# Ordering the edges of a graph layer by two levels of matrix products ahead of the edge stage

## The chip, the cores and the metric

One core of one Trainium2 chip runs the whole program. The metric is device time of one execution in microseconds (us). The engines are TensorE (PE in the profile, its weight loads PEld), VectorE (DVE), ScalarE (ACT), GpSimd (POOL) and the queue of SyncE (SP); a "q" behind an engine's name stands for its sequencer, which issues DMAs.

## What is computed

A residual graph layer over 50,000 nodes of 256 values, with 50,000 edges (`dst` ascending) of two relations:

```python
h = jnp.maximum(_layernorm(x, axis=-1), 0.0)
S = feat[src]                                  # feat is h
msgs = where(rel == r, relu(relu(S @ W[r].T + b[r]) @ W[r].T + b[r]))   # r = 0, 1
agg = jax.ops.segment_sum(msgs, dst, num_segments=n_nodes)
gates = agg @ W_ih.T + b_ih + b_hh             # then an LSTM cell without state
...                                            # and a three-layer MLP on each node
x = x + result
```

## The kernel before, in words

The program has three stretches, one after another.

**Head.** Edges have to be sorted so that the 256 edges of a "pair" (two tiles of 128) share a relation. SP loads `src`, `dst` and `rel` into `edge_i` as 125 rows by 400 columns (four blocks of 100 columns), then the weights, then zeroes `agg` in DRAM with 24 DMAs of `zeros` (L466), two in flight, 11 of them ahead of the edge stage and the others between its first steps. DVE works out a slot for every edge by running sums (L754 to L799). The sorting itself is `hot_batch` and `place`: for a batch of four columns DVE builds one-hot matrices (which tile, which lane; L821, L826, L829), ACT multiplies the third part of an edge's numbers in (L626), and four matmuls (L1042) add the edges' numbers into their slots in one PSUM bank. The moving operand of such a matmul is `hot_tile[:, q, :, :, c]`: 300 columns of f16, four elements (8 bytes) apart. `copy_block` and `decode_block` (L632, L837 to L846) turn a block's bank into `src_slot` and `dst_slot`. Block 0 is sorted in the head, 25 batches; blocks 1 to 3 (75 batches) are sorted within steps 8 to 32, 56 to 80 and 104 to 128 of the edge stage. The weights are transposed and split into f16 parts (L1034, L618, L805) before block 0 is placed.

**Edge stage.** 200 pairs in a software pipeline of steps (`run_steps`, unrolled by 8, six loops). For a pair: SP loads its indices (`src_ring`, L490); POOL gathers its 256 rows of `x` with two indirect DMAs (L589); DVE and ACT normalise (L925, L676); PE transposes into bank `B_T` (L1089), which it may not do before DVE has read the pair before out of it (`wait_from(pe, s_ready, k.n)`); two matmul layers (L1105, L1121). Two pairs make a quad: rows with the same `dst` are summed by matmuls (L1138), ACT copies to `summed` (L647), and POOL adds four tiles into `agg` with four indirect DMAs (L577). A quad's scatter waits until the quad before has landed; the first waits for all of the zeroing (L570). The POOL queue's order is: at every odd step four scatters of quad (step - 5)/2, then four gathers for pairs step + 7 and step + 8; so 24 gathers, of 12 pairs, go ahead of the first scatter.

**Node stage.** 98 units of 512 nodes; gates and MLP (L1170 to L1200). The change does not touch it.

Of the kernel before, what the change touches and what calls it, by code (L numbers as in the profile page):

```python
# [37 lines left out]
BLOCKS = 4  # L38
ROWS = 125
COLS = EDGES // BLOCKS // ROWS  # L40
PAIR = 2 * P

BLOCK_PAIRS = (ROWS * COLS + 2 * (PAIR - 1)) // PAIR
BLOCK_TILES = 2 * BLOCK_PAIRS
BLOCK_SLOTS = BLOCK_PAIRS * PAIR
PAIRS = BLOCKS * BLOCK_PAIRS
# [10 lines left out]
BATCH = 4  # L57
BATCHES = COLS // BATCH
HOT_SLOTS = 4


PLACE_FROM = [None, 8, 56, 104]
DECODE_AT = [None, 32, 80, 128]
assert all(DECODE_AT[b] - PLACE_FROM[b] == BATCHES - 1 for b in range(1, BLOCKS))

# [10 lines left out]
ZERO_EARLY = 11  # L76
# [15 lines left out]
class At:  # L92


    def __init__(self, j, u, unroll, near=0):
        self.j, self.u, self.unroll, self.near = j, u, unroll, near

    def __add__(self, off):
        return At(self.j, self.u + off, self.unroll, self.near)

    def __sub__(self, off):
        return At(self.j, self.u - off, self.unroll, self.near)
# [21 lines left out]

    def batch(self):

        for b in range(1, BLOCKS):
            first = self.near + self.u
            if PLACE_FROM[b] <= first < PLACE_FROM[b] + BATCHES:
                return b, self.n - PLACE_FROM[b] + b * BATCHES, (first - PLACE_FROM[b] + b * BATCHES) % HOT_SLOTS  # L130
        return None
# [17 lines left out]
def run_steps(eng, first, loops, last, unroll, step):  # L149

    n = first
    for lo, hi in loops:
        while n < lo:
            step(At(0, n, unroll))
            n += 1
        with eng.Fori(lo // unroll, hi // unroll) as j:
            for u in range(unroll):
                step(At(j, u, unroll, lo))
        n = hi
    while n < last:  # L160
        step(At(0, n, unroll))
        n += 1


def build(nc, x, src, dst, rel, w_rel, b_rel, w_ih, b_ih, b_hh, w1, b1, w2, b2, w3, b3, out):
    ctx = ExitStack()
    with ctx:
# [17 lines left out]
        ones = sb("ones", [P, P])  # L185
# [4 lines left out]
        pair_start = sb("pair_start", [1, BLOCKS, BLOCK_PAIRS])  # L190
# [21 lines left out]
        b3_all = sb("b3_all", [P, D])  # L212

# [26 lines left out]
        prep_ctx = ExitStack()  # L240

        def tmp(name, shape, dt=F32):
            return prep_ctx.enter_context(nc.sbuf_tensor(name, shape, dt))

        upper = tmp("upper", [P, P])
        zeros = tmp("zeros", [P, ZERO_W])
        edge_i = tmp("edge_i", [ROWS, 3, BLOCKS, COLS], I32)
        rel_f = tmp("rel_f", [ROWS, BLOCKS, COLS])
        is_rel = tmp("is_rel", [ROWS, 2, BLOCKS, COLS])
        cum = tmp("cum", [ROWS, 2, BLOCKS, COLS])  # L250
        row_total = tmp("row_total", [ROWS, 2 * BLOCKS])
        prefix = tmp("prefix", [P, 4 * BLOCKS])
        slot_a = tmp("slot_a", [ROWS, BLOCKS, COLS])
        slot_b = tmp("slot_b", [ROWS, BLOCKS, COLS])
        slot_i = tmp("slot_i", [ROWS, BLOCKS, COLS], I32)
        tile_i = tmp("tile_i", [ROWS, BLOCKS, COLS], I32)
        tile16 = tmp("tile16", [ROWS, BLOCKS * COLS], F16)
        lane16 = tmp("lane16", [ROWS, BLOCKS * COLS], F16)
        parts_i = tmp("parts_i", [ROWS, PARTS, BLOCKS * COLS], I32)
        mixed_i = tmp("mixed_i", [ROWS, 2, BLOCKS * COLS], I32)  # L260
        dst_1 = tmp("dst_1", [ROWS, BLOCKS * COLS], I32)
        parts16 = tmp("parts16", [ROWS, PARTS - 1, BLOCKS * COLS], F16)
        last_part = tmp("last_part", [ROWS, BLOCKS * COLS])

        iota16 = tmp("iota16", [ROWS, P, BATCH], F16)
        hot_lane = tmp("hot_lane", [ROWS, HOT_SLOTS, P, BATCH], F16)
        hot_is = tmp("hot_is", [ROWS, HOT_SLOTS, BLOCK_TILES, BATCH], F16)
        hot_tile = tmp("hot_tile", [ROWS, HOT_SLOTS, PARTS, BLOCK_TILES, BATCH], F16)
        placed = tmp("placed", [P, PARTS, BLOCKS * BLOCK_TILES], I32)
        src_rest = tmp("src_rest", [P, BLOCKS * BLOCK_TILES], I32)  # L270
        dst_high = tmp("dst_high", [P, BLOCKS * BLOCK_TILES], I32)
        dst_plus = tmp("dst_plus", [P, BLOCKS * BLOCK_TILES])
        dst_mark = tmp("dst_mark", [P, BLOCKS * BLOCK_TILES])
        dst_row_sb = tmp("dst_row_sb", [BLOCK_TILES, BLOCKS, P])
        rel_nat = tmp("rel_nat", [P, NUM_REL, KH, D])
        ih_nat = tmp("ih_nat", [P, CHUNKS, D])
        w1_nat = tmp("w1_nat", [P, D])
        w2_nat = tmp("w2_nat", [P, RH])
        w3_nat = tmp("w3_nat", [P, KH, RH])
        brel_row = tmp("brel_row", [2, NUM_REL * D])  # L280
        brel_hi = tmp("brel_hi", [2, NUM_REL * D], F16)
        prep_ctx.close()


        agg_in = sb("agg_in", [P, 2, UT, D])
        row_hi = sb("row_hi", [P, 2, UT, D], F16)
        row_lo = sb("row_lo", [P, 2, UT, D], F16)
        a_hi = sb("a_hi", [P, 2, UT, KH, P], F16)
        a_lo = sb("a_lo", [P, 2, UT, KH, P], F16)
        g_i = sb("g_i", [P, 2, UNIT])  # L290
        g_g = sb("g_g", [P, 2, UNIT])
        g_o = sb("g_o", [P, 2, UNIT])
        cell = sb("cell", [P, 2, UNIT])
        tcell = sb("tcell", [P, 2, UNIT])
        hn = sb("hn", [P, 2, UNIT])
        hn_hi = sb("hn_hi", [P, 2, KH, UNIT], F16)
        hn_lo = sb("hn_lo", [P, 2, KH, UNIT], F16)
        x1 = sb("x1", [P, UNIT])
        x1_hi = sb("x1_hi", [P, UNIT], F16)
        x1_lo = sb("x1_lo", [P, UNIT], F16)  # L300
        x2 = sb("x2", [P, UNIT])
        x2_hi = sb("x2_hi", [P, UNIT], F16)
        x2_lo = sb("x2_lo", [P, UNIT], F16)
        y = sb("y", [P, Y_SLOTS, UT, D])


# [4 lines left out]
        agg_zeroed = [sem(f"agg_zeroed{i}") for i in range(2)]  # L311
        prep = sem("prep")
        totals_ready = sem("totals_ready")
        prefix_ready = sem("prefix_ready")
        prefix_read = sem("prefix_read")
        hot_is_ready = sem("hot_is_ready")
        iota_ready = sem("iota_ready")
        hot_ready = sem("hot_ready")
        hot_last_ready = sem("hot_last_ready")
        hot_used = sem("hot_used")  # L320
        block_placed = sem("block_placed")
        block_out = sem("block_out")
        pair_rel_ready = sem("pair_rel_ready")
        src_slots_ready = sem("src_slots_ready")
# [4 lines left out]
        bank_cleared = sem("bank_cleared")  # L329
# [89 lines left out]
        B_T, B_P, B_H, B_M, B_G = (bank[0], bank[1], bank[2:4], bank[4:6], bank[6:8])  # L419
# [3 lines left out]
        EDGE_RUN = dict(loops=((16, 32), (40, 56), (56, 80), (88, 104), (104, 128), (136, PAIRS - 16)), unroll=8)  # L423
# [5 lines left out]

        ROWS_COL = PARTS * BLOCK_TILES  # L430
        assert ROWS_COL + P <= 512

# [10 lines left out]
        def _(sp):  # L443
            for i, t in enumerate((src, dst, rel)):
                sp.dma_start(edge_i[:, i, :, :], t.rearrange("(b p c) -> p b c", b=BLOCKS, c=COLS)).then_inc(edges_in, 16)
            for r in range(NUM_REL):
                sp.dma_start(rel_nat[:, r, :, :], w_rel[r, :, :].rearrange("(c p) i -> p c i", p=P)).then_inc(weights_in, 16)
            for c in range(CHUNKS // KH):

                row = CHUNK_ROWS[c]  # L450
                sp.dma_start(ih_nat[:, c::CHUNKS // KH, :],
                             w_ih[row:row + D, :].rearrange("(h p) i -> p h i", p=P)).then_inc(weights_in, 16)
            sp.dma_start(w1_nat[:, :], w1).then_inc(weights_in, 16)
            sp.dma_start(w2_nat[:, :], w2).then_inc(weights_in, 16)
            sp.dma_start(w3_nat[:, :, :], w3.rearrange("(c p) i -> p c i", p=P)).then_inc(weights_in, 16)
# [6 lines left out]
            def zero_piece(i):  # L462

                if i >= 2:
                    sp.wait_ge(agg_zeroed[i % 2], 16 * (i // 2))
                sp.dma_start(agg_z[:, i * per:(i + 1) * per, :],  # L466
                             zeros[:, :].unsqueeze(1).to_broadcast([P, per, ZERO_W])).then_inc(agg_zeroed[i % 2], 16)

            def store_rows(b):
                sp.wait_ge(dst_row_ready, b + 1)  # L470
                sp.dma_start(dst_rows[b * BLOCK_TILES:(b + 1) * BLOCK_TILES, :],
                             dst_row_sb[:, b, :]).then_inc(dst_rows_stored, 16)
# [770 lines left out]
```

## Time and profile before

| | us |
|---|---|
| median of 3 runs | 2547.61 |
| lowest, highest | 2544.59, 2547.79 |
| profiled execution, its own time | 2545.99 |
| span of that execution, first to last instruction | 2544.3 |
| mean granted TensorE clock | 0.96 of full |

The span is what the rows below are measured in, from its start; 1.7 us of the execution's own time lie around it. Head, edge stage and node stage can be told apart in the page's forty slices (63.6 us each): POOL is idle in the first, then busy to slice 23, then only issues node DMAs.

### The profile page before, as it was taken

The page shows a single profiled execution, that of the slowest core. Times are in us where ns is not written, and L with a number is a line of the kernel's source. Part 1 is how long each engine was busy: PE and PEld are TensorE (multiplying, and loading weights), DVE is VectorE, ACT ScalarE, POOL GpSimd, SP SyncE. Part 2 cuts the span into 40 slices and gives each one's busy share as a digit, 9 for nine tenths or more (in the row PEclk, how much of TensorE's full clock was granted, in tenths as well). Part 3 has the DMA queues.
Part 4 walks back from the last instruction along what each step waited for, and adds up shares of the span by engine and source line. Part 5 has one row for each costly group of instructions (what it writes and reads, how often), then busy time and mean ns, then how long its engine had stood idle before and what let it go on. Part 6 is the DMA issues. An engine that isn't in the chain of part 4 may idle for free.

```text
span 2544.3 us, 50650 instructions
## 1 busy us (share of the span) xinstructions
PE 2204.3 (87%) x14435; PEld 1439.4 (57%) x14436; DVE 1851.4 (73%) x4659; ACT 1654.9 (65%) x3695; POOL 1127.7 (44%) x909
## 2 busy tenths in 40 slices
PE   5458897888978889777778399999999999999997
PEld 2346676666866667666666154555555554555453
DVE  7347786677767777666666288888888888888886
ACT  5347786777867787666666266666666666666664
POOL 0338888888888888888887200000000000000000
PEclk8789999999999999999999699999999999999998
DMA  9975565556555556555565478888788888888886
GB/s 357 372 243 100 102 109 103 100 100 103 105 103 101 101 100 110 103 103 102 103 104 88 93 160 189 191 194 187 190 191 193 189 188 190 192 193 186 190 191 153
DMA packets 382327, 392.62 MB, mean 154 GB/s; under 512 B 259333, under 2 KB 312853, under 8 KB 376087
## 3 DMA queue, kind: packets, MB, share of 16 engines
q0 software_dynamic: 90912, 156.30, 36.5%
q1 hardware_dynamic: 288803, 234.97, 32.9%
q8 instruction: 52, 0.85, 0.1%
q10 hardware_dynamic: 2516, 0.14, 0.1%
q14 instruction: 44, 0.36, 0.0%
HBM read 183.79 MB, written 155.92 MB: 134 GB/s over the span
## 4 chain that ended last, share of the span: by engine, by line
PE 57%; POOL 16%; issue 13%; DMA 6%; ACT 5%; DVE 1%; SPq 1%; POOLq 0%; ACTq 0%; DVEq 0%
PE bank L1170 30%; POOL agg L577 10%; POOL xg L589 6%; PE bank L1200 5%; PE bank L1182 5%; DMA agg<-zeros 4%; PE bank L1138 3%; PE bank L1105 3%; PE bank L1042 3%; PE bank L1190 2%; PE bank L1121 2%; PE bank L1089 2%; ACT hot_tile L626 2%; ACT xn L676 2%; DMA agg<-summed,scatter_idx 1%
## 5 line engine op out<-in xcount | busy, mean ns | idle before, releaser
L1170 PE MATMUL bank<-a_hi,ihT 128*128 128x512 f16 x2352 | 700.8, 380 | 41.9 <-DMA a_lo<-row_lo 41.9
L577 POOL DMA_INDIRECT agg<-summed,scatter_idx x400 | 647.8, 1619 | 184.7 <-issue 117.3
L600 POOL DMA_DIRECT2D y<-in_x x98 | 84.0, 857 | 1021.3 <-DVE y L975 999.6
L589 POOL DMA_INDIRECT xg<-in_x,src_ring x400 | 394.5, 986 | 200.8 <-issue 120.1
L1170 PE MATMUL bank<-a_lo,ihT 128*128 128x512 f16 x1176 | 446.4, 380 | 0.0
L1170 PEld LDWEIGHTS bank<-a_hi,ihT 128*128 128x128 f16 x2352 | 230.3, 98 | 320.3 <-issue 43.8
L1138 PE MATMUL bank<-m_hi,same 128*128 128x256 f16 x1000 | 245.3, 289 | 117.2 <-DVE m_lo L868 117.2
L1121 PE MATMUL bank<-relT,h_hi 128*128 x1600 | 319.1, 274 | 0.0
L659 ACT ACTIVATE count_tmp<-same_before 128x128 f16<-128x128 f16 (+3 forms) x400 | 183.9, 466 | 200.2 <-DVE same_before L931 199.9
L925 DVE BATCH_NORM_STATS2 stats<-xg 128x6 f32<-128x256 f32 x400 | 149.5, 415 | 220.1 <-DMA xg<-in_x,src_ring 220.1
L1105 PE MATMUL bank<-s_hi,relT 128*128 128x256 f16 x1600 | 292.2, 278 | 0.0
L879 DVE SCALAR_TENSOR_TENSOR s_lo<-bank,s_hi 128x512 f16<-128x512 f32 x200 | 136.2, 681 | 158.9 <-ACT s_hi L652 154.1
L1138 PE MATMUL bank<-m_lo,same 128*128 128x256 f16 x1000 | 244.8, 288 | 0.0
L1105 PE MATMUL bank<-s_lo,relT 128*128 128x256 f16 x800 | 222.4, 278 | 0.0
L1121 PE MATMUL bank<-relT,h_lo 128*128 x800 | 219.1, 274 | 0.0
L676 ACT ACTIVATE xn<-xg,shift,rstd 128x256 f32<-128x256 f32 x400 | 216.8, 594 | 0.0
L1089 PE MATMUL bank<-ident,xn 128*128 128x128 f32 x800 | 130.8, 288 | 81.7 <-ACT xn L676 60.7
L652 ACT ACTIVATE s_hi<-bank 128x512 f16<-128x512 f32 x200 | 120.5, 603 | 117.0 <-PE bank L1089 116.6
L1170 PEld LDWEIGHTS bank<-a_lo,ihT 128*128 128x128 f16 x1176 | 115.2, 98 | 139.3 <-issue 0.8
L718 ACT ACTIVATE x<-bank,b_col 128x512 f32<-128x512 f32 x98 | 67.3, 687 | 188.8 <-PE bank L1182 188.8
L698 ACT ACTIVATE g_o<-bank,gate_b 128x512 f32<-128x512 f32 x196 | 134.8, 688 | 78.9 <-PE bank L1170 78.9
L1138 PEld LDWEIGHTS bank<-m_hi,same 128*128 128x128 f16 x1000 | 103.1, 103 | 145.7 <-issue 88.2
(138 smaller groups left out, 4884.5 us busy)
## 6 DMA issues: line engine op xcount, KB each, us to landing
agg<-zeros SPq DMA_DIRECT2D x24, 2112.0 KB, 10.9
agg_in<-agg SPq DMA_DIRECT2D x98, 512.0 KB, 4.6
y<-in_x POOLq DMA_DIRECT2D x98, 512.0 KB, 8.1
out<-y SPq DMA_DIRECT2D x98, 512.0 KB, 7.9
dst_ring<-dst_rows SPq DMA_DIRECT2D x100, 256.0 KB
xg<-in_x,src_ring POOLq DMA_INDIRECT x400
agg<-summed,scatter_idx POOLq DMA_INDIRECT x400
src_ring<-src_slot SPq DMA_DIRECT2D x200, 1.0 KB
```

The source lines that it names most:

```text
L577: nc.gpsimd.indirect_dma_start(out=agg[:, :], out_offset=bass.IndirectOffsetOnAxis(ap=scatter_idx[:, e.slot(8), t % 2:t % 2 + 1], axis=0), ...
L589: nc.gpsimd.indirect_dma_start(out=xg[:, k.slot(8), t, :], out_offset=None, in_=x[:, :], in_offset=bass.IndirectOffsetOnAxis(ap=src_ring[: ...
L659: last = nc.scalar.activation(count_tmp[:, k.quad.slot(2), blocks, :], same_before[:, k.quad.slot(2), blocks, :], ACT.Copy, accum_out=befo ...
L676: last = nc.scalar.activation(xn[:, k.slot(2), t, :], xg[:, k.slot(8), t, :], ACT.Identity, bias=shift[:, k.slot(2), t:t + 1], scale=rstd[ ...
L698: nc.scalar.activation(to[:, half, :], N_C[c % 3][:, :], fn, bias=gate_b[:, col:col + 1], scale=1.0 / AGG_SCALE).then_inc(gate_ready, 1)
L879: nc.vector.scalar_tensor_tensor(out=s_lo[:, k.slot(2), :], in0=B_T[:, :], scalar=0.0, in1=s_hi[:, k.slot(2), :], op0=ALU.max, op1=ALU.sub ...
L925: last = nc.vector.bn_stats(stats[:, k.slot(2), t, :], xg[:, k.slot(8), t, :])
L1089: last = nc.tensor.transpose(B_T[:, c:c + P], xn[:, k.slot(2), t, h * P:(h + 1) * P], ident[:, :])
L1105: last = nc.tensor.matmul(ps, lhs, rhs, start=False, stop=i == len(todo) - 1)
L1121: last = nc.tensor.matmul(ps, lhs, rhs, start=False, stop=i == len(todo) - 1)
L1138: last = nc.tensor.matmul(ps, lhs, rhs, start=i == 0, stop=i == len(todo) - 1)
L1170: last = nc.tensor.matmul(N_C[c % 3][:, :], lhs, rhs, start=i == 0, stop=i == len(todo) - 1)
```

## The change

Edges are loaded in columns of 125 consecutive edges (400 columns, four groups of 100) and turned on PE. A class is one of four quarters of the node range times one of two relations. The slots are counted by matmuls (`totals`, `behind`, `fold`). The edges of one column that belong to one class fill neighbouring slots, so they touch at most two tiles: a column has 16 pieces (8 classes, even or odd tile). Level one (`columns`) puts every column's edges on their lanes, once for each piece: 400 matmuls of 48 moving columns. `turn` transposes the result so that columns lie on partitions (192 matmuls, 48 copies). Level two (`piece`) adds 100 columns at once into their tiles: 192 matmuls of 400 moving columns. All of it stands ahead of the edge stage, with the weights behind it. SP issues the zeroing right behind the edge loads, all 24 DMAs with three in flight; ACT's queue takes the weight loads. The `s` transposes get two banks and lose their wait; the steps of the edge stage lose their batches, and it is one loop instead of six. There are 200 pairs before and after.

```diff
-BLOCKS = 4
+GROUP = 100
+COL_GROUPS = COLS // GROUP
...
+WINDOWS = 2 * CLASSES
+WV = PARTS * WINDOWS
+BATCH = 10
+HW = WINDOWS // 2
+TURNS = WV // 4
...
+ZERO_FLIGHT = 3
...
+        hot_lane = tmp("hot_lane", [ROWS, HOT_SLOTS, P, BATCH], F16)
+        hot_win = tmp("hot_win", [ROWS, WINDOWS, GROUP], F16)
+        win_parts = tmp("win_parts", [ROWS, 2, PARTS, WINDOWS, GROUP], F16)
+        col_parts = tmp("col_parts", [P, 2, GROUP, WV], F16)
+        turned_parts = tmp("turned_parts", [GROUP, 2, WV, P], F16)
+        hot_tile = tmp("hot_tile", [GROUP, 2, TILES, HW], F16)
...
-        B_T, B_P, B_H, B_M, B_G = (bank[0], bank[1], bank[2:4], bank[4:6], bank[6:8])
+        B_T, B_H, B_M, B_G = (bank[0:2], bank[2:4], bank[4:6], bank[6:8])
...
-        EDGE_RUN = dict(loops=((16, 32), (40, 56), (56, 80), (88, 104), (104, 128), (136, PAIRS - 16)), unroll=8)
+        EDGE_RUN = dict(loops=((16, PAIRS - 16),), unroll=8)
...
+            for i, t in enumerate((rel, dst, src)):
+                sp.dma_start(edge_i[:, i, :, :], t.rearrange("(p q e) -> p q e", q=COL_GROUPS, e=ROWS)).then_inc(edges_in, 16)
             sp.wait_ge(zero_tile, 1)
-            sp.wait_ge(edges_in, 48)
-            sp.wait_ge(weights_in, 16 * WEIGHT_LOADS)
...
+            for i in range(ZERO_DMAS):
+                if i >= ZERO_FLIGHT:
+                    sp.wait_ge(agg_zeroed[i % ZERO_FLIGHT], 16 * (i // ZERO_FLIGHT))
...
             sp.wait_ge(src_slots_ready, 1)
...
+            def cols_copy(n):
+                act.wait_ge(cols_done, n + 1)
+                i, b = n // BATCHES, n % BATCHES
+                wait_from(act, turn_done, (i - 1) * TURNS)
+                nc.scalar.copy(col_parts[:, i % 2, b * BATCH:(b + 1) * BATCH, :].rearrange("p c w -> p (c w)"),
+                               E_COLS[n % 3][:, 0:BATCH * WV]).then_inc(cols_out, 1)
+            def turn_copy(i, g):
+                act.wait_ge(turn_done, i * TURNS + g + 1)
+                wait_from(act, piece_done, (i - 1) * BATCHES)
+                nc.scalar.copy(turned_parts[:, i % 2, g * 4:(g + 1) * 4, :].rearrange("p w l -> p (w l)"),
+                               E_TURN[g % 2][0:GROUP, :]).then_inc(turn_out, 1)
...
+            for k in range(CLASSES):
+                nc.vector.tensor_scalar(in_class[:, k, :], cls16[:, :], float(k), 2.0, ALU.is_equal,
+                                        ALU.mult).then_inc(in_class_ready, 1)
...
+            for k in range(CLASSES):
+                dve.wait_ge(rank_done, k + 1)
+                y_k = E_RANK[k % 4][0:ROWS, 0:COLS]
+                if k == 0:
+                    last = nc.vector.tensor_scalar(slot[:, :], y_k, base_of(k), None, ALU.add)
+                else:
+                    dve.wait_ge(rank_read, k)
+                    last = nc.vector.scalar_tensor_tensor(out=slot[:, :], in0=y_k, scalar=base_of(k), in1=slot[:, :],
+                                                          op0=ALU.add, op1=ALU.max)
+                last.then_inc(rank_read, 1)
...
+            def windows(i):
+                cols = slice(i * GROUP, (i + 1) * GROUP)
+                chained(nc.vector.tensor_tensor(hot_win[:, :, :], iota_win[:, :, :],
+                                                win16[:, cols].unsqueeze(1).to_broadcast([ROWS, WINDOWS, GROUP]),
+                                                ALU.is_equal))
+                wait_from(dve, cols_done, (i - 1) * BATCHES)
+                nc.vector.tensor_tensor(win_parts[:, i % 2, :, :, :],
+                                                hot_win[:, :, :].unsqueeze(1).to_broadcast([ROWS, PARTS, WINDOWS, GROUP]),
+                                                parts16[:, :, cols].unsqueeze(2).to_broadcast([ROWS, PARTS, WINDOWS, GROUP]),
+                                                ALU.mult).then_inc(win_ready, 1)
+            def lanes(n):
+                wait_from(dve, cols_done, n - HOT_SLOTS + 1)
+                nc.vector.tensor_tensor(hot_lane[:, n % HOT_SLOTS, :, :], iota_lane[:, :, :],
+                                        lane16[:, n * BATCH:(n + 1) * BATCH].unsqueeze(1).to_broadcast([ROWS, P, BATCH]),
+                                        ALU.is_equal).then_inc(lane_ready, 1)
+            def tiles(i, h):
+                wait_from(dve, piece_done, i * BATCHES)
+                nc.vector.tensor_tensor(hot_tile[:, h, :, :], iota_hot[:, :, :],
+                                        win_tile[:, i, :, :].rearrange("p k o -> p (k o)")[:, h * HW:(h + 1) * HW].unsqueeze(1)
+                                        .to_broadcast([GROUP, TILES, HW]), ALU.is_equal).then_inc(tile_ready, 1)
...
+            def columns(n):
+                i, b = n // BATCHES, n % BATCHES
+                pe.wait_ge(win_ready, i + 1)
+                pe.wait_ge(lane_ready, n + 1)
+                wait_from(pe, cols_out, n - 2)
+                for c in range(BATCH):
+                    last = nc.tensor.matmul(E_COLS[n % 3][:, c * WV:(c + 1) * WV], hot_lane[:, n % HOT_SLOTS, :, c],
+                                            win_parts[:, i % 2, :, :, b * BATCH + c].rearrange("p n w -> p (n w)"),
+                                            start=True, stop=True)
+                last.then_inc(cols_done, 1)
+            def turn(i, g):
+                pe.wait_ge(cols_out, (i + 1) * BATCHES)
+                wait_from(pe, turn_out, i * TURNS + g - 1)
+                for w in range(4):
+                    last = nc.tensor.matmul(E_TURN[g % 2][0:GROUP, w * P:(w + 1) * P], col_parts[:, i % 2, :, g * 4 + w],
+                                            ident16[:, :], start=True, stop=True)
+                last.then_inc(turn_done, 1)
+            def piece(i, b):
+                pe.wait_ge(turn_out, (i + 1) * TURNS)
+                for w in range(b * WINDOWS // BATCHES, (b + 1) * WINDOWS // BATCHES):
+                    pe.wait_ge(tile_ready, 2 * i + w // HW + 1)
+                    for n in range(PARTS):
+                        last = nc.tensor.matmul(E_PLACE[n][:, 0:TILES], turned_parts[:, i % 2, n * WINDOWS + w, :],
+                                         hot_tile[:, w // HW, :, w % HW],
+                                                start=i == 0 and w == 0, stop=i == COL_GROUPS - 1 and w == WINDOWS - 1)
+                last.then_inc(piece_done, 1)
+            for i in range(COL_GROUPS + 1):
+                for b in range(BATCHES):
+                    if i < COL_GROUPS:
+                        columns(i * BATCHES + b)
+                    if i:
+                        piece(i - 1, b)
+                if i < COL_GROUPS:
+                    if i == 0:
+                        pe.wait_ge(sums_read, 1)
+                    for g in range(TURNS):
+                        turn(i, g)
...
-                    wait_from(pe, s_ready, k.n)
...
-                            last = nc.tensor.transpose(B_T[:, c:c + P],
+                            last = nc.tensor.transpose(B_T[k.slot(2)][:, c:c + P],
...
-                if at.batch():
```

## Rows read from the trace of the kernel before

**Rows 1.** The page: span, and two lines of the forty slices

```profile
span 2544.3 us, 50650 instructions
...
POOL 0338888888888888888887200000000000000000
...
GB/s 357 372 243 100 102 109 103 100 100 103 105 103 101 101 100 110 103 103 102 103 104 88 93 160 189 191 194 187 190 191 193 189 188 190 192 193 186 190 191 153
```

**Rows 2.** Windows: us, busy PE, PEld, DVE, ACT, POOL, clock, DMA, GB/s

```profile
468.00:649.90 181.90, 157.16 (x1206) 120.26 (x1207) 138.84 (x455) 141.97 (x394) 147.84 (x112) 0.98 0.59 102
...
778.90:960.40 181.50, 155.46 (x1205) 119.35 (x1206) 138.62 (x455) 141.81 (x394) 147.34 (x112) 0.99 0.60 102
960.40:1357.80 397.40, 320.26 (x2680) 268.79 (x2678) 258.75 (x887) 262.64 (x697) 321.80 (x248) 0.96 0.59 104
```

**Rows 3.** Groups on POOL, 340 to 455 us: busy, mean ns, idle before

```profile
L577 POOL DMA_INDIRECT agg<-summed,scatter_idx x36 | 57.9, 1607 | 11.0 <-issue 11.0
L589 POOL DMA_INDIRECT xg<-in_x,src_ring x36 | 35.3, 980 | 11.0 <-issue 11.0
```

**Rows 4.** Timeline of POOL, head: start, us, instruction, idle before, releaser

```profile
74.81 1.21 POOL L589 DMA_INDIRECT xg<-in_x,src_ring  x1 [72.64 <-DMA src_ring<-src_slot]
...
109.12 0.94 POOL L589 DMA_INDIRECT xg<-in_x,src_ring  x1 [6.82 <-DMA src_ring<-src_slot]
...
159.72 1.61 POOL L577 DMA_INDIRECT agg<-summed,scatter_idx  x1 [48.42 <-DMA agg<-zeros]
```

**Rows 5.** Timeline of SP's queue in the head

```profile
15.10 48.90 SPq L466 DMA_DIRECT2D agg<-zeros  x11
64.04 8.92 SPq L490 DMA_DIRECT2D src_ring<-src_slot  x8
```

**Rows 6.** Chain of waits: start, us, what; the last piece of zeroing

```profile
147.91 10.86 DMA agg<-zeros
```

**Rows 7.** Timeline of DVE in the head

```profile
10.61 0.37 DVE L754 CAST rel_f<-edge_i 125x400 f32<-125x400 int32 x1 [5.60 <-DMA edge_i<-in_edge_type]
...
15.61 0.58 DVE L772 CUSTOM_DVE_ANT_0 parts_i<-mixed_i 125x800 uint16<-125x800 uint16 x1
16.22 0.17 DVE L774 COPY prefix<-bank 128x16 f32<-128x16 f32 x1
...
19.37 0.57 DVE L789 SCALAR_TENSOR_TENSOR slot_i<-slot_a,slot_b 125x400 int32<-125x400 f32 x1
...
22.35 1.29 DVE L805 TENSOR_TENSOR relT<-bank,relT 128x512 f16<-128x512 f32 x2
...
28.20 0.35 DVE L821 TENSOR_TENSOR hot_is<-iota,tile 125x400 f16<-125x400 f16 x1
28.47 0.41 DVE L826 TENSOR_TENSOR hot_lane<-iota,lane 125x512 f16<-125x512 f16 x1
28.81 0.55 DVE L829 TENSOR_TENSOR hot_tile<-hot_is,parts 125x800 f16<-125x800 f16 x1
29.29 0.35 DVE L821 TENSOR_TENSOR hot_is<-iota,tile 125x400 f16<-125x400 f16 x1
```

**Rows 8.** Timeline of PE in a step with a batch, at full granted clock

```profile
331.80 1.24 PE L1042 MATMUL bank<-hot_tile,hot_lane 125*128 125x300 f16 x4
332.86 0.62 PE L1089 MATMUL bank<-ident,xn 128*128 128x128 f32 x4
333.31 0.27 PE L1098 MATMUL bank<-ones,brel_parts 128*128 128x256 f16 x1
333.42 0.38 PE L1105 MATMUL bank<-s_hi,relT 128*128 128x256 f16 x2
```

**Rows 9.** Line L1042, weight loads: ns least/median/most, first and last start

```profile
L1042 PEld LDWEIGHTS bank<-hot_tile,hot_lane x400: 110/115/142, 30.0 to 951.1; 125*128 125x128 f16 x134
```

**Rows 10.** Timeline of ACT in the head

```profile
16.20 0.59 ACT L618 CAST relT<-bank 128x512 f16<-128x512 f32 x1 [8.43 <-PE bank L1034]
...
82.37 0.29 ACT L666 ACTIVATE std<-mean_var,eps 128x2 f32<-128x2 f32 x1 [22.37 <-DVE mean_var L874]
...
104.23 0.31 ACT L659 ACTIVATE count_tmp<-same_before 128x128 f16<-128x128 f16 x1 [4.71 <-DVE same_before L931]
...
112.73 1.07 ACT L647 COPY summed<-bank 128x512 f32<-128x512 f32 x2 [1.03 <-PE bank L1138]
```

More of the change, by code:

```diff
@@ L443, in _ @@
         def _(sp):
[L444 to L452, printed above, removed]
@@ new lines, in _ @@
+            chained(nc.vector.tensor_reduce(rank[:, :], before_q[:, :, :], AXIS_X, ALU.add))
+            chained(nc.vector.tensor_tensor(sel[:, :, :], rank[:, :].unsqueeze(1).to_broadcast(square),
+                                            iota4[:, :].unsqueeze(2).to_broadcast(square), ALU.is_equal))
+            for r in range(NUM_REL):
+                last = nc.vector.tensor_tensor(spread[:, :, r, :], sel[:, :, :],
+                                               size[:, :, r].unsqueeze(1).to_broadcast(square), ALU.mult)
@@ new lines, in _, with base_of @@
+            for r in range(NUM_REL):
+                last = nc.vector.tensor_tensor(spread_b[:, :, r, :], sel[:, :, :].rearrange("p o q -> p q o"),
+                                               base_s[:, 0:QUARTERS, r].unsqueeze(1).to_broadcast(square), ALU.mult)
+            chained(last)
+            chained(nc.vector.tensor_reduce(base[:, :, :], spread_b[:, :, :, :], AXIS_X, ALU.add))
+            def base_of(k):
+                return base[0:ROWS, k // NUM_REL, k % NUM_REL:k % NUM_REL + 1]
@@ new lines, in _ @@
+            pe.wait_ge(fold_ready, 1)
+            for k in range(CLASSES):
+                pe.wait_ge(in_class_ready, k + 1)
+                for i in range(COL_GROUPS):
+                    c = i * CLASSES + k
+                    last = nc.tensor.matmul(E_SUM[0:GROUP, c:c + 1], in_class[:, k, i * GROUP:(i + 1) * GROUP],
+                                            half16[0:ROWS, :], start=True, stop=True)
+            last.then_inc(totals_done, 1)
+            pe.wait_ge(totals_ready, 1)
+            for i in range(COL_GROUPS):
+                nc.tensor.matmul(E_SUM[:, 64:64 + CLASSES], ones16[0:GROUP, 0:P], totals[:, i, :],
+                                 start=i == 0, stop=i == COL_GROUPS - 1)
@@ new lines, in _ @@
+            for j in range(COL_GROUPS):
+                for i in range(j + 1):
+                    last = nc.tensor.matmul(E_SUM[0:GROUP, 128 + j * CLASSES:128 + (j + 1) * CLASSES],
+                                            behind[:, i, j * GROUP:(j + 1) * GROUP], totals[:, i, :], start=i == 0, stop=i == j)
+            last.then_inc(sums_done, 1)
+            for k in range(CLASSES):
+                wait_from(pe, rank_read, k - 3)
+                y_k = E_RANK[k % 4][0:ROWS, 0:COLS]
+                nc.tensor.matmul(y_k, fold[:, :], in_class[:, k, :], start=True, stop=False)
+                for i in range(COL_GROUPS):
+                    last = nc.tensor.matmul(y_k, totals[:, i, k:k + 1].to_broadcast([GROUP, ROWS]), behind[:, i, :], start=False, stop=i == COL_GROUPS - 1)
+                last.then_inc(rank_done, 1)
@@ L1030, in _ @@
+            for q in range(COL_GROUPS):
+                last = nc.tensor.transpose(E_COLS[0][0:GROUP, q * P:(q + 1) * P], dst_slot[:, q * GROUP:(q + 1) * GROUP],
+                                           ident[:, :])
+            last.then_inc(dst_turned, 1)
             pe.wait_ge(weights_in, 16 * WEIGHT_LOADS)
```

534 lines of the change are left out of this document (267 added, 267 removed).

## The prediction, made before the changed kernel ran

> **What bounds the kernel now.** I read the page first, for which engine is full in which stretch. In the edge stage it is POOL: from the fourth slice to the 22nd it is busy at eight tenths, while the DMA engines, which move 357 and 372 GB/s in the first two slices, fall to some 100 [rows 1]. The windows of the edge stage come next, cut at the first scatter of a quad. The reader is to see that the pace hardly depends on what the other engines do: 14 quads with batches take 181.9 and 181.5 us (12.99 and 12.96 us a quad), 31 quads without take 397.4 us (12.82), although in a quad without batches DVE and ACT have a sixth less to do and PE a twelfth [rows 2]. The groups on POOL say why. A scatter is 1.607 us, a gather 0.980 us, and before each POOL sits idle for 0.30 us put down to "issue", not to another engine (11.0 us over 36); 4 x 1.91 + 4 x 1.28 = 12.76 us a quad [rows 3]. So from the first scatter on the edge stage is a queue of POOL instructions, and the removed work lies beside it.
>
> What then sets the end is when the first scatter starts. The timeline of POOL shows it at 159.72 us, after 48.42 us of waiting for the zeroing [rows 4]; SP's queue began the zeroing at 15.10 us [rows 5] and the chain's last piece lands at 147.91 + 10.86 = 158.77 us [rows 6]. That is 24 pieces in 143.7 us, 5.99 us each, in the slices in which the DMA engines move more than anywhere else [rows 1]. Sorting block 0 was done in time: POOL was ready at 159.7 - 48.4 = 111.3 us.
>
> So the time changes by (new start of the first scatter - 159.7) plus a little for the pace. Two chains compete for that start: zeroing, and sorting followed by the filling of the pipeline.
>
> **Zeroing.** Its first issue moves from 15.1 us to behind three edge loads, about 4.5 us. The weights, about 1.6 MB by the sizes of their tensors, share the DMA engines from another queue, as the same bytes went ahead of it before; they cost less than one piece of 2.1 MB, under 6 us. At 5.99 us a piece the end moves to 148 to 154 us. With three in flight SP has issued the last some 18 us earlier, and only behind that can it load `src_ring`: a cost only if sorting ends before 136 us.
>
> **Sorting, up to the first placing matmul.** Edges are on chip at 10.6 us before [rows 7], and the loads stay first in their queue. After that, in order, on DVE and PE:
> - casts and turns until `dst` is in PSUM: two casts (0.37 us for 400 columns) and eight f32 transposes at 0.11 us ((333.31 - 332.86) / 4 [rows 8]), with handovers 2.5 us;
> - four passes over PSUM of 400 columns: 512 take 0.65 us (1.29 for two), so 0.5 to 0.6 each, 2.3 us;
> - eight class masks at some 0.3 us, 2.4 us; two copies, four integer passes (0.28 each) and the sum at 0.58: 2.8 us;
> - about 30 passes of 4 to 32 elements, each waiting for the last: 0.17 us like the copy of 16 columns and a wait, 0.19 us, 5.6 us;
> - eight slot passes at 0.6 us (0.57 for a pass of 400 with two operands), 4.8 us, and six to make lane and window, 3.0 us;
> - the first `windows` and `lanes`.
>
> The last have a good scale in the one-hot passes: 400, 512 and 800 columns follow one another at 0.27, 0.34 and 0.48 us, 0.065 us plus 0.525 ns a column [rows 7]. `windows` has 1600 + 4800 columns, 3.5 us, a `lanes` 1280, 0.74 us. The sum is 27.6 us; with two round trips to PE it is 29.5, so placing starts at 40 us.
>
> **Placing.** Three engines share it. DVE has 4 x 6400 + 40 x 1280 + 8 x 3200 = 102,400 columns, 57 us. ACT has 88 copies of 480 or 512 columns at 0.5 to 0.6 us [rows 10], about 48 us. PE has 784 matmuls and is the longest:
> - `columns`: 400 matmuls that each need a new weight load with strided columns. The only such load here takes 0.115 us [rows 9]; streaming 48 columns is below that. 400 x 0.115 = 46 us. From below, with the load hidden, 48 columns at the price below give 17 us; from above, twice the load, 92 us.
> - `turn`: 192 matmuls, but ACT paces them. Two banks take turns: four matmuls 0.44, a copy 0.59, two handovers 0.3, so 1.33 us for two, 0.67 each, 32 us for 48, and 4 x 0.9 us at the group ends, 36 us. From below ACT alone at 0.5: 24 us.
> - `piece`: 192 matmuls of 400 columns that lie eight f16 elements (16 bytes) apart. L1042 is nearest: 300 columns 8 bytes apart start every (332.86 - 331.80) / 4 = 0.265 us, at full clock, 0.88 ns a column; contiguous operands of 256 columns, right behind it, every 0.11 us (0.38 - 0.27), 0.43 ns a column [rows 8]. Stride, not the multiplying, sets that pace. At 0.88 ns 400 columns take 0.354 us, 68 us in all. From below, as if contiguous, 33 us; from above, twice the price, 136 us.
>
> Groups of PE's work follow one another in its program, so these add: 46 + 36 + 68 = 150 us; DVE and ACT lie beside it. With `turn` in front of the pieces that wait for its last copy, nothing else is free to fill its gaps. Placing ends at 190 us; a copy and three decoding passes later, at 193 us, `src_slot` is there. Queued behind PE's matmuls are the weight transposes, about 5 us by their DVE side (1.29 us for two of eight groups [rows 7]); they fit beside the loading of indices and the first gathers.
>
> The row on `piece` is one where a rule bears on it. On the page "SBUF — State Buffer" (section "Door 1: The DMA port swizzle", in its note on cachelines) the Trainium skill says that a line is 16 bytes, that at least two accesses to a line are needed for full bandwidth, and that each crossing to a new line pays. The operand of L1042 has two accesses to a line and runs at half the contiguous pace all the same, so the first part differs from this trace; for a column per line no row here has a price. By the row's price a piece is 68 us; if the rule's crossing cost as much again it would be 136 us. I take 68, the nearest row, and keep 136 for a rival.
>
> **Filling the pipeline.** From the issue of `src_ring` (64.04) to POOL being ready (111.3) took 47 us. Of that, the first landing took 74.81 - 64.04 = 10.8 us and the later wait for `src_ring` 6.8 us [rows 4, 5], both beside zeroing, as was ACT's 4.7 us for `dst_ring` [rows 10]. With the DMA engines idle I give the landing 2.5 us and drop the 6.8: 47 - 8.3 - 6.8 = 32; 24 gathers at 1.25 us (30 us) and a landing give the same, and ACT's first `std` to the second `summed` copy took 31.4 us. A little for the weights: 35 us, with 47 as the upper bound.
>
> **Edge stage.** The removed batches give 14 x (0.17 + 0.14) = 4.3 us in two blocks [rows 2] and less in the first, 5 us in all. Two banks for `s` give nothing, since POOL's queue hides PE. One loop instead of six lies in the same 5 us. Node stage: unchanged.
>
> **Sum.** First scatter at 193 + 35 = 228 us, 68 later; minus 5: +63 us. Against the profiled execution's 2545.99 us this is 2609 us. That execution lies 1.6 us below the median, within its spread, so I leave it.
>
> **Rivals.**
> - *A line for each column.* `piece` takes twice the price of L1042 per column, 136 us: 2609 + 68 = 2677 us. For it: the price already doubled from contiguous to two columns per 16 bytes. Against: that price also fits an operand that passes one element at a time at 1.2 GHz, whatever the stride, and then it doubles no more. It is the cacheline rule of the Trainium skill's page "SBUF — State Buffer" as a mechanism of this kernel.
> - *PE is cheaper than the rows say.* Weight loads vanish behind other matmuls and `columns` is paced by `lanes` (40 x 0.74 = 30 us), and `turn` runs at ACT's 24 us: 150 - 16 - 12 = 122, +35, 2581 us; with `piece` at the contiguous price too, 87 us, 2546 us, no change. Against the last: rows 8 show the strided price at full clock.
> - *Faster: sorting hides under the zeroing.* The first scatter then starts where the zeroing ends, at about 150 us: -10 - 5, 2531 us. It decides if `src_slot` is there by 150 - 35 = 115 us, so if placing takes 72 us and not 150. DVE's 57 and ACT's 48 us would allow it; PE's `piece` at 68 leaves nothing for the rest, so both its price and that of `columns` would have to be halved and `turn` hidden.
> - *The change does not move the bound.* If the edge stage's pace dropped without the batches, POOL's own instructions and issues would still fill 12.76 of the 12.82 us [rows 3]: at most 0.06 us on 94 quads, 6 us more. That would be a term, 2603 us, not another sign.
>
> **How the numbers follow.** A difference of 0.2% (5 us) is about what a measurement of this kernel can tell from no change. My forecast (2590 to 2630) 0.46, a line for each column 0.27 (up to 2695 with dearer weight loads), PE cheaper 0.18, of which 0.04 ends within 5 us, faster 0.05, all else slower 0.04. Together: faster 0.05, same 0.04, slower 0.91. The range leaves out the faster end and the dearest case: 2565 to 2690 us.
>
> **What would show it.** In the changed profile: zeroing lands near 150 us; POOL's first scatter much later and not put down to zeroing; the GB/s line dropping far below 100 between the end of zeroing and the first gathers; `piece` matmuls 0.35 us apart (0.7 for the line rival, 0.17 for the cheap one); `columns` 0.115 apart; quads at 12.8 us. A first scatter before 165 us, or a quad below 12.6 us, would prove me wrong.

## The result, and the profile after

The changed kernel takes 2682.4 us (median of 8, 2678.9 to 2688.4) against 2547.7 us of the kernel before beside it: 1.053 times as long, 95% interval 1.052 to 1.055. The profiled execution took 2685.4 us, its span is 2683.7 us, 139.4 us more than before. The forecast was slower, by 61 to 63 us; the loss is a little over twice that.

The page after: the span, and three lines of the forty slices, now 67.1 us each.

```profile
span 2683.7 us, 50523 instructions
...
POOL 0000788888888888888888720000000000000000
PEclk7555999999999899999999979999999999999998
...
GB/s 397 413 0 2 115 105 102 104 100 102 103 104 102 100 102 102 104 101 100 102 104 104 86 102 168 191 192 192 189 190 188 190 190 191 190 190 191 190 194 150
```

POOL starts four slices in instead of one [rows 1]. For two slices after the zeroing the DMA engines move nothing: the chip waits for the order of the edges.

The timeline of POOL after (start, us, instruction, idle before and releaser):

```profile
265.71 1.21 POOL L604 DMA_INDIRECT xg<-in_x,src_ring  x1 [263.15 <-DMA src_ring<-src_slot]
...
301.37 1.61 POOL L592 DMA_INDIRECT agg<-summed,scatter_idx  x1 [5.54 <-ACT summed L681]
```

The first scatter is at 301.37 us instead of 159.72, 141.7 us later, and it no longer waits for zeroing [rows 4] but for the pipeline to fill. That is the whole loss: what follows the first scatter takes 2683.7 - 301.4 = 2382.3 us, against 2544.3 - 159.7 = 2384.6 before.

SP's queue after:

```profile
3.24 116.51 SPq L492 DMA_DIRECT2D agg<-zeros  x24
262.99 12.47 SPq L501 DMA_DIRECT2D src_ring<-src_slot  x11
```

The zeroing is issued by 119.4 us (the last starts at 3.24 + 116.51 less its own issue) and a piece takes 15.4 us to land by the page, so it ends near 135 us; then the queue waits for `src_slot` until 263.

Where the time before that went, in windows cut at PE's phases: us, busy time (count) of PE, PEld, DVE, ACT and POOL, granted clock, DMA share, GB/s.

```profile
44.60:65.60 21.00, 20.18 (x148) 19.16 (x149) 17.39 (x22) 11.96 (x21) 0.00 (x0) 0.50 1.02 423
65.60:109.00 43.40, 43.40 (x152) 15.92 (x152) 8.52 (x8) 6.25 (x12) 0.00 (x0) 0.50 1.01 426
109.00:119.40 10.40, 10.40 (x52) 9.75 (x50) 6.50 (x6) 6.45 (x11) 0.00 (x0) 0.50 1.01 425
...
226.60:261.20 34.60, 33.92 (x48) 5.97 (x48) 0.00 (x0) 0.59 (x2) 0.00 (x0) 0.50 0.00 0
```

The first row is `columns` and `turn` of the first group, the second `columns` beside `piece`, the third a group's `turn`, the last the 48 pieces that end placing. PE is busy throughout, at the lower granted clock level (0.50, 1.2 GHz). The groups of 30 to 270 us give the terms (busy, mean ns of one, idle before):

```profile
L1187 PE MATMUL bank<-hot_tile,turned_parts 100*128 100x400 f16 x192 | 140.9, 884 | 0.7 <-ACT turned_parts L657 0.7
L1167 PE MATMUL bank<-win_parts,hot_lane 125*128 125x48 f16 x400 | 43.1, 275 | 18.5 <-DVE hot_lane L895 18.5
L1177 PE MATMUL bank<-ident,col_parts 128*100 128x128 f16 x192 | 42.5, 404 | 0.7 <-ACT col_parts L650 0.7
...
L1177 PEld LDWEIGHTS bank<-ident,col_parts 128*100 128x100 f16 x192 | 40.0, 291 | 6.6 <-issue 4.0
```

The 192 pieces are the cost. A timeline of PE shows their pace, since a merged row runs from the first start to the modelled end of the last:

```profile
172.78 1.12 PE L1167 MATMUL bank<-win_parts,hot_lane 125*128 125x48 f16 x10
173.71 2.30 PE L1187 MATMUL bank<-hot_tile,turned_parts 100*128 100x400 f16 x3
```

Three pieces in 2.30 us, the last 0.88: (2.30 - 0.88) / 2 = 0.71 us start to start (median of all 0.704), 1.76 ns for each of 400 columns 16 bytes apart. The columns of L1042 in the kernel before, 8 bytes apart, cost half of that [rows 8]. Ten `columns` matmuls take 173.71 - 172.78 = 0.93 us.

### The profile page after: what moved, and what is told of

It reads as the page before. It is cut to its first block, busy times and chain, and to the rows that moved or that the text cites. A ratio compares the mean times of both kernels' runs of the same rounds, so it can differ in the third digit from the quotient of the medians.

```text
span 2683.7 us, 50523 instructions
## 1 busy us (share of the span) xinstructions
PE 2332.5 (87%) x14897; PEld 1514.3 (56%) x14898; DVE 1809.3 (67%) x4438; ACT 1585.7 (59%) x3382; POOL 1126.8 (42%) x912
## 4 chain that ended last, share of the span: by engine, by line
PE 50%; POOL 26%; issue 18%; ACT 2%; ACTq 1%; DVE 1%; DMA 1%; POOLq 1%; SPq 0%; DVEq 0%
PE bank L1308 28%; POOL agg L592 17%; POOL xg L604 10%; PE bank L1187 5%; PE bank L1338 5%; PE bank L1320 5%; PE bank L1328 2%; PE bank L1177 2%; PE bank L1167 1%; PE bank L1289 1%; PE bank L1256 1%; ACTq L633 0%; DMA agg<-summed,scatter_idx 0%; PE bank L1272 0%; ACT xn L710 0%
## 5 line engine op out<-in xcount | busy, mean ns | idle before, releaser
L1289 PE MATMUL bank<-m_hi,same 128*128 128x256 f16 x1000 | 267.7, 305 | 202.0 <-DVE m_lo L976 202.0
L1308 PEld LDWEIGHTS bank<-a_hi,ihT 128*128 128x128 f16 x2352 | 230.3, 98 | 316.0 <-issue 39.3
L1256 PE MATMUL bank<-s_hi,relT 128*128 128x256 f16 x1600 | 285.6, 274 | 0.0
L1289 PE MATMUL bank<-m_lo,same 128*128 128x256 f16 x1000 | 266.9, 305 | 0.0
L1289 PEld LDWEIGHTS bank<-m_hi,same 128*128 128x128 f16 x1000 | 108.7, 109 | 247.8 <-issue 204.6
L726 ACT ACTIVATE g_o<-bank,gate_b 128x512 f32<-128x512 f32 x196 | 134.7, 687 | 79.0 <-PE bank L1308 79.0
L1256 PEld LDWEIGHTS bank<-s_hi,relT 128*128 x1600 | 157.9, 99 | 19.6
## 6 DMA issues: line engine op xcount, KB each, us to landing
agg<-zeros SPq DMA_DIRECT2D x24, 2112.0 KB, 15.4
```

The source lines that it names most:

```text
L726: nc.scalar.activation(to[:, half, :], N_C[c % 3][:, :], fn, bias=gate_b[:, col:col + 1], scale=1.0 / AGG_SCALE).then_inc(gate_ready, 1)
L1256: last = nc.tensor.matmul(ps, lhs, rhs, start=False, stop=i == len(todo) - 1)
L1289: last = nc.tensor.matmul(ps, lhs, rhs, start=i == 0, stop=i == len(todo) - 1)
L1308: last = nc.tensor.matmul(N_C[c % 3][:, :], lhs, rhs, start=i == 0, stop=i == len(todo) - 1)
```

## The experiments

No kernel here leaves work out. The table has the profiled execution of each, in us: when the first scatter starts, the span, and what is left behind the first scatter.

| kernel | first scatter | span | span less first scatter |
|---|---|---|---|
| before | 159.7 | 2544.3 | 2384.6 |
| after | 301.4 | 2683.7 | 2382.3 |
| e1, tiles side by side | 226.4 | 2608.3 | 2381.9 |
| e2, tiles 8 bytes apart | 231.2 | 2611.7 | 2380.5 |
| e3, one bank | 296.3 | 2676.3 | 2380.0 |
| e4, iotas first | 311.4 | 2693.5 | 2382.1 |
| e5, `col_parts` side by side | 286.4 | 2665.8 | 2379.4 |
| e8, weights on SP | 291.6 | 2675.1 | 2383.5 |
| e6, e1 + e5 + e8 | 204.4 | 2589.8 | 2385.4 |
| e7, before with early zeroing | 158.0 | 2540.5 | 2382.5 |

The last column moves by 6 us in all while the first scatter moves by 153 us. So each kernel's time is read from when its first scatter starts, and the theories below are about what delays it. My theory was that a moving column pays for a line of its own; the rivals were that the matmul itself or the low clock makes a piece slow, and that DVE, ACT or the weight loads hold placing.

**e1: the 400 columns side by side.**

```diff
-        hot_tile = tmp("hot_tile", [GROUP, 2, TILES, HW], F16)
+        hot_tile = tmp("hot_tile", [GROUP, 2, HW, TILES], F16)
...
-                                         hot_tile[:, w // HW, :, w % HW],
+                                         hot_tile[:, w // HW, w % HW, :],
```

> The changed kernel with hot_tile laid out so that the 400 moving columns of a piece matmul lie side by side (f16, 2 bytes apart instead of 16). Stride theory (a column costs a line of its own): the piece matmuls start every 0.17 us at the full clock or 0.33 us at the lower one instead of 0.704, so 192 of them give back 71 to 103 us: 2580 to 2611 us. Rival (the 0.704 us belong to the matmul itself: 100 rows, accumulation over three banks, or the clock, which was low for the whole of placing): start to start stays near 0.70 us and the time near 2682 us. Second rival: DVE, whose passes for the tiles lose their pace, becomes the bound of placing: less than 40 us given back, with PE waiting for tile passes.

Measured: 2604.8 us (median of 4), 1.022 times before (1.020 to 1.024). The groups of PE of this kernel, 30 to 260 us:

```profile
L1187 PE MATMUL bank<-hot_tile,turned_parts 100*128 100x400 f16 x192 | 63.6, 496 | 0.7 <-ACT turned_parts L657 0.7
```

77 us of busy time less for the same 192 products: layout alone, so the rival of the matmul itself falls. A row of PE's timeline has three pieces beside `columns`:

```profile
103.57 1.18 PE L1187 MATMUL bank<-hot_tile,turned_parts 100*128 100x400 f16 x3
```

The median start to start is 0.333 us, 400 columns at 1.2 GHz, and 0.169 us only in the last group, where the granted clock rose. DVE's tile passes went from 1.82 to 3.49 us each now that one operand is broadcast along the inner dimension (in e2, with the broadcast one dimension further out, they stay at 1.82); eight of them stay beside PE, so the second rival falls too.

**e2: the columns 8 bytes apart, as in the kernel before.**

```diff
-        hot_tile = tmp("hot_tile", [GROUP, 2, TILES, HW], F16)
+        hot_tile = tmp("hot_tile", [GROUP, 2, 2, TILES, 4], F16)
...
-                                         hot_tile[:, w // HW, :, w % HW],
+                                         hot_tile[:, w // HW, w % HW // 4, :, w % 4],
```

> The changed kernel with hot_tile split so that the columns of a piece matmul lie 8 bytes apart, as in the kernel before, instead of 16. If a 16-byte line is the unit, two columns share one: 0.35 us start to start (the kernel before: 0.265 us for 300 columns), 192 x 0.35 = 67 us given back, 2615 us. If any stride costs the same per column and the low clock doubled the price, 0.70 us stays and 2682 us with it.

Measured: 2613.4 us (one run). A row of PE's timeline, and the row of its window 39.2 to 194.0 us (all of placing):

```profile
171.40 5.11 PE L1187 MATMUL bank<-hot_tile,turned_parts 100*128 100x400 f16 x14 [0.68 <-ACT turned_parts L657]
```

```profile
39.20:194.00 154.80, 149.92 (x794) 103.15 (x795) 60.77 (x69) 51.13 (x90) 0.90 (x1) 0.50 0.61 256
```

(5.11 - 0.53) / 13 = 0.352 us start to start (median 0.354): 0.88 ns a column at 1.2 GHz, the price that the kernel before shows at 2.4 GHz [rows 8]. So the price is not one of the clock, and the rival of the low clock falls. The head of the kernel before shows the same, at a granted clock of 0.50 first and of 1.00 then, where PE runs L1042 (window, busy time and count of PE, PEld, DVE, ACT and POOL, clock, DMA share, GB/s):

```profile
30.10:34.90 4.80, 4.80 (x18) 1.78 (x19) 4.80 (x14) 4.80 (x19) 0.00 (x0) 0.50 1.00 422
35.00:57.70 22.70, 22.70 (x84) 8.04 (x83) 20.69 (x57) 21.37 (x78) 0.00 (x0) 1.00 1.01 426
```

Its matmuls of 300 columns start every 0.267 us (median) at either level.

Twice the stride costs twice as much from 8 to 16 bytes, but not in proportion beyond: the 48 columns of `columns` lie 200 bytes apart, and their matmuls start every 0.093 us, at most 1.95 ns a column. Two columns to a line or one, and then no dearer, is what a price for each line, as in the rival *A line for each column*, would give; no run has a further stride that would tell a line from the distance alone. With this price the time is 2613 us, 4 us above the 2609 of the prediction's sum.

**e3: one bank for `s`, and its wait.**

```diff
-        B_T, B_H, B_M, B_G = (bank[0:2], bank[2:4], bank[4:6], bank[6:8])
+        B_T, B_H, B_M, B_G = ([bank[0], bank[0]], bank[2:4], bank[4:6], bank[6:8])
...
+                    wait_from(pe, s_ready, k.n)
```

> The changed kernel with one bank for s and the wait for s_ready put back. Theory that POOL's queue sets the pace of the edge stage: quads stay at 12.87 us and the time at 2682 us, within 0.2%. Rival, that the second bank bought something that a loss elsewhere hides: quads longer by 0.1 us or more, 2692 us or more.

Measured: 2678.2 us (median of 5; the change 2682.4). The windows from the first scatter of the first quad to that of the 95th, first of the changed kernel, then of this one:

```profile
301.30:1510.90 1209.60, 964.23 (x8026) 807.08 (x8023) 779.33 (x2667) 790.37 (x2098) 980.46 (x752) 0.95 0.59 103
```

```profile
296.20:1504.20 1208.00, 967.46 (x8026) 808.91 (x8023) 779.34 (x2667) 790.51 (x2098) 978.82 (x752) 0.95 0.58 103
```

94 quads take 12.87 and 12.85 us each. The second bank buys nothing; POOL's queue sets the pace, as in rows 3. The 5 us by which this first scatter is earlier are those by which placing started earlier (39.7 against 44.7 us); that start hangs on ACT's loads (e4) and differs from run to run.

**e4: ACT's iota copies ahead of its weight loads.** DVE's first window pass waited 9.71 us for `iota_hot` in the changed kernel: ACT's queue had been issuing weight loads until 33.3 us.

```profile
40.12 0.99 DVE L882 TENSOR_TENSOR hot_win<-iota_win,win 125x1600 f16<-125x1600 f16 x1 [9.71 <-ACT iota_hot L641]
```

```diff
+            act.wait_ge(consts, 1)
+            nc.scalar.copy(iota_lane[:, :, :], iotaf[0:ROWS, :].unsqueeze(2).to_broadcast([ROWS, P, BATCH]))
...
             act.dma_start(brel_row[:, :], b_rel.rearrange("r d -> (r d)").partition_broadcast(2)).then_inc(weights_in, 16)
```

> The changed kernel with ACT's three iota copies ahead of its weight loads. Theory: the loads, issued while the zeroing fills the DMA engines, held ACT until 33.3 us and with it DVE's first window pass (9.7 us idle), so placing starts 9 to 10 us earlier and the time falls to 2672 us. Rival: the start of placing waits for something else next (the lane passes, the slots), or the weights come too late for PE behind placing: 2680 us or more.

Measured: 2693.0 us, 10 us slower than the change, where I expected 10 us faster. ACT's timeline of this kernel:

```profile
5.18 2.85 ACT L625 CAST iota_hot<-iota_tile 100x3200 f16<-100x3200 f32 x1
...
26.63 17.88 ACTq L638 DMA_DIRECT2D ih_nat<-in_L_gnn_W_ih  x3
...
55.26 1.48 ACT L648 CAST col_parts<-bank 128x480 f16<-128x480 f32 x3 [47.23 <-issue]
```

The iotas were early and placing began at 35.0 us, but the wait moved: the same loads, the first of them issued at 2.60 us instead of 0.88 and so more of them beside the zeroing, held ACT until 55 us, and the first copy of placed columns with it. The first three issues took 0.46 to 0.62 us each, those behind them, beside the zeroing, 1.5 to 11.5. The first half of my theory stands, the saving does not.

**e8: the weight loads on SP's queue, ahead of the zeroing.**

```diff
+            for r in range(NUM_REL):
+                sp.dma_start(rel_nat[:, r, :, :], w_rel[r, :, :].rearrange("(c p) i -> p c i", p=P)).then_inc(weights_in, 16)
...
             sp.wait_ge(zero_tile, 1)
...
-                act.dma_start(rel_nat[:, r, :, :], w_rel[r, :, :].rearrange("(c p) i -> p c i", p=P)).then_inc(weights_in, 16)
```

> The changed kernel with the eight weight loads on SP's queue between the edge loads and the zeroing (where they were before) instead of on ACT's. Theory: ACT's engine is held by issuing loads whose queue is slow beside the zeroing, 33 us here and 55 us with the iotas first; without them the window pass starts at 30 us, the column copies find ACT free, placing starts at 34 to 36 us and nothing is held in its first group: 2670 to 2674 us. The zeroing starts some 5 us later and still ends over 100 us before the first scatter, so that costs nothing. Rival: zeroing behind the weights matters, or placing waits for something else: 2680 us or more.

Measured: 2676.9 us (median of 4, 2675.5 to 2677.7). A row of ACT's timeline:

```profile
36.14 0.56 ACT L650 CAST col_parts<-bank 128x480 f16<-128x480 f32 x1 [23.40 <-PE bank L1167]
```

ACT now waits for PE, placing starts at 35.0 us and the first scatter comes 9.8 us earlier than in the profiled change. Two small loads that stay on ACT's queue, the second `b_col` and `b_all`, are issued in 0.66 and 0.67 us here, before the zeroing begins; beside it they took 1.34 and 1.19 us in the change, and 2.57 and 2.25 in e4. So the zeroing lengthens them. The median gains 5.6 us, less than the 8 to 12 I expected (and 3.5 us when each is taken against the runs of the kernel before beside it, 131.2 us of loss for 134.7): the profiled run of the change was on its late side, and in the other profiles with ACT's loads ahead of the iotas placing starts anywhere from 39.3 to 46.1 us.

**e5: `col_parts` side by side.**

```diff
-        col_parts = tmp("col_parts", [P, 2, GROUP, WV], F16)
+        col_parts = tmp("col_parts", [P, 2, WV, GROUP], F16)
...
-                    last = nc.tensor.matmul(E_TURN[g % 2][0:GROUP, w * P:(w + 1) * P], col_parts[:, i % 2, :, g * 4 + w],
+                    last = nc.tensor.matmul(E_TURN[g % 2][0:GROUP, w * P:(w + 1) * P], col_parts[:, i % 2, g * 4 + w, :],
```

> The changed kernel with col_parts laid out so that the 100 stationary columns of a turn matmul lie side by side instead of 96 bytes apart; ACT's copies then write 200 bytes apart instead. Stride theory for weight loads too: a turn's load falls from 0.297 us and matmuls start every 0.1 us instead of 0.200; a group of 12 turns is then paced by ACT, 8 us instead of 10.4, so 10 us less in all: 2672 us. Rival: the load is not what paces a turn, 10.4 us stay, 2682 us. A third way: ACT's strided writes cost more than the loads gain, its copies of 480 columns take over 0.94 us and pace the columns instead.

Measured: 2667.5 us (one run). The weight loads of `turn` in this kernel:

```profile
L1177 PEld LDWEIGHTS bank<-ident,col_parts 128*100 128x100 f16 x192 | 22.2, 195 | 14.3 <-issue 13.7
```

0.195 us instead of 0.291, and the matmuls start every 0.107 us instead of 0.200. ACT's copies with strided writes took 0.568 instead of 0.559 us, so the third way falls. Of the 15 us, some 5 are again the start of placing (39.3 us); the turns give the other 10.

**e6: e1, e5 and e8 together.**

> The last two edits and the contiguous hot_tile together, the best version of the two-level order that the runs so far point to. If the three gains add: 2605 (hot_tile alone) - 10 (turn) - 10 (weights) = 2585 us, first scatter near 207 us, still slower than the kernel before. If placing is then short enough to keep the TensorE clock at its higher level, pieces start every 0.17 us instead of 0.33 and the time is 2555 us. If the gains overlap because ACT paces placing once PE is cheap: 2595 us or more.

Measured: 2587.9 us (median of 4), 1.016 times before (1.015 to 1.018). The gains add, 2585 expected. The groups of PE:

```profile
L1187 PE MATMUL bank<-hot_tile,turned_parts 100*128 100x400 f16 x192 | 64.0, 498 | 0.7 <-ACT turned_parts L657 0.7
...
L1177 PE MATMUL bank<-ident,col_parts 128*100 128x128 f16 x192 | 25.9, 303 | 6.8 <-ACT turned_parts L657 5.7 <-ACT col_parts L650 0.7
```

ACT's copies now hold `turn` a little, and the clock stays at its lower level for most of placing, so pieces still start every 0.333 us (median), and every 0.169 us only from 159 us on. Placing takes 129 us and ends at 165.1 us; with 39 us of decoding and filling the first scatter comes at 204.4 us. Even this version loses 42 us to the kernel before.

**e7: the kernel before, with the zeroing early.**

```diff
-            sp.wait_ge(edges_in, 48)
-            sp.wait_ge(weights_in, 16 * WEIGHT_LOADS)
...
-                if i >= 2:
-                    sp.wait_ge(agg_zeroed[i % 2], 16 * (i // 2))
+                if i >= 3:
+                    sp.wait_ge(agg_zeroed[i % 3], 16 * (i // 3))
```

> The kernel before with one part of the change alone: the zeroing no longer waits for the edge and weight loads to land, and has three pieces in flight instead of two. Its first issue moves from 15.1 to about 10.5 us and a piece takes 5.1 us instead of 5.99 (119.4 us for 23 issues in the changed kernel), so the zeroing ends near 135 us. Theory that the first scatter of the kernel before waits for the zeroing alone: it moves from 159.7 to 135 to 140 us and the time falls by 20 to 25 us, to 2523 to 2528 us. Rival: the 5.99 us came from sharing the DMA engines with gathers and index loads, which are still there, so a third piece in flight gains nothing and only the 4.6 us of the start remain: 2543 us. Second rival: with more pieces in flight the index loads and gathers land later, and sorting plus filling becomes the last to arrive, 2530 to 2550 us.

Measured: 2543.2 us (median of 11) against 2545.7 us, ratio 0.9994 (0.9985 to 1.0003): no difference that can be told, and the first rival's 2543. The window between the fill and the first scatter, 99 to 158 us:

```profile
99.00:158.00 59.00, 40.87 (x344) 33.41 (x341) 31.64 (x108) 34.30 (x89) 3.58 (x5) 0.96 0.97 397
```

The DMA engines are at 0.97 and 397 GB/s there (391 in the kernel before, 99 to 160 us). In this stretch a third piece in flight moves no more bytes, and over all each piece is slower to land (15.6 us instead of 10.9). The stretch ahead of it is not full:

```profile
75.00:85.00 10.00, 1.09 (x4) 0.72 (x4) 2.57 (x12) 2.17 (x5) 7.61 (x8) 0.50 0.70 254
```

13 of the 24 pieces still stand between SP's first steps, and four of them take from 72.3 to 105.7 us to land, where four took 21 us before that. So an earlier start and a third piece are worth nothing here. What all 24 pieces ahead of the edge stage, as in the change, would be worth in the kernel before is not shown: no run has it.

## Why the prediction was right or wrong

- **What sets the end: held.** Time equals the start of the first scatter plus a constant, within 6 us, in ten kernels. The edge stage gave 2.3 us, not 5, and the 2.3 are no more than kernels with the same edge stage differ by: quads take 12.87 us after against 12.88 over all of before, though before they took 12.82 without batches [rows 2]. Why the batches' absence did not bring that pace everywhere is open; the kernels above differ by as much (12.84 to 12.89).
- **Zeroing: off to the good side, without effect.** It ended near 135 us, not 148 to 154. A piece took 5.5 us on average (131.6 us for 24); the 5.99 that I took from before includes a stretch, 74 to 108 us, in which four pieces between the first steps took 34 us.
- **Start of placing: 44.7 us, not 40.** DVE's chain was as long as summed and began earlier (edges were on chip at 6.8 us, slots ready at 30.4), but I priced the move of the weight loads to ACT's queue by its bytes alone. What it cost was ACT itself, 33 us of issuing, and 9.7 us of DVE behind it (e4, e8).
- **DVE and ACT in placing: held.** 57.4 and 50.5 us of busy time in the windows, 57 and 48 predicted, both beside PE.
- **PE in placing: the step that failed.** 150 us predicted, 216 measured. `columns` took 400 x 0.093 = 37 us, not 46. `turn` took 4 x 10.4 = 42 us, not 36, and not for ACT's sake: its strided weight load paced it, a matmul every 0.200 us where I had 0.11 (e5). `piece` took 192 x 0.704 = 135 us, not 68, and this term is nearly the whole miss. I had taken the price of the nearest row, 0.88 ns for columns 8 bytes apart, for columns 16 bytes apart, and kept twice the price for the rival *A line for each column*; that rival is what happened, with 2677 us named and 2682 measured. That it came so near is in part luck, as `columns` came 9 us cheaper and `turn` 6 dearer. e2 shows that the price was right for its own stride, and e1 that stride makes the difference.
- **The rule.** The Trainium skill's page "SBUF — State Buffer" (section "Door 1: The DMA port swizzle", the note on cachelines) says that crossing to a new 16-byte line pays. The runs agree where it counted: 0.354 us with two columns to a line, 0.704 with one. Its two accesses to a line were full bandwidth only at the lower clock level, near enough (0.354 against 0.333 us); at 2.4 GHz L1042 paid double [rows 8]. I had read the trace of before on that side alone, and from it I argued the rule down. What no run shows is the price of 16 bytes at the higher level.
- **Filling: 38.4 us** from the issue of `src_ring` to the first scatter, 35 predicted. The landing (2.7 us) and the 24 gathers (30.1 us) were as summed; POOL then stood 5.54 us for ACT's `summed`.

The sum again, with measured terms: 44.7 + 216.5 + 1.8 for decoding + 38.4 = 301.4 us; the miss against 228 is 4.7 + 66.5 - 1.2 + 3.4 us. The direction, the place and the range held; the size of one term did not, and so neither did the forecast of 61 to 63 us.

## What to carry to other kernels

A layout that suits the engine that writes a tile can double what the engine that reads it pays, as here: lay the moving operand of a matmul side by side, and let the writer's passes be slower if they are hidden anyway (e1). When a price is taken from a row, ask in which variable the new case lies outside it, and in which direction a second point would lie; here two points (2 and 8 bytes) already leaned upward. And work that was taken out of a stage bound by another engine gave back nothing that can be told from noise, while the work ahead of that stage was paid in full.

## What the runs showed of the hardware that was not expected

- An f16 moving column costs TensorE 0.42 ns (side by side, 2.4 GHz), 0.83 ns (side by side, 1.2 GHz), 0.88 to 0.89 ns 8 bytes apart at either level and 1.76 ns 16 bytes apart at 1.2 GHz.
- Weight loads of 100 columns 96 bytes apart took 0.291 us, side by side 0.195 us.
- The granted clock fell in PE's pause before placing (30.9 us in the changed kernel) and stayed at the lower level through 216 us of placing in which PE was busy nearly without a gap; with the pieces side by side it rose in the last group (178.4 us in e1), where nothing but pieces ran.
- A DMA issue on ACT's queue took 1.2 to 11.5 us while SP's zeroing filled the DMA engines, and held ACT's copies queued behind it.
